# Cross attention in GpSimd's stream: group 1 of the next context is split behind all row sums of head 2

**Profile.** One profiled execution on the slowest core, in us unless ns is written; L12 is line 12 of the kernel. 1 busy time (PEld: TensorE's weight loads), 2 busy tenths in 40 slices (PEclk: granted clock), 3 DMA queues, 4 the chain that ended last, 5 costly groups with the idle time before them and its releaser, 6 DMA issues. The chain is left out here.

```text
span 3007.1 us, 52915 instructions
## 1 busy us (share of the span) xinstructions
PE 2844.3 (95%) x16796; PEld 2596.4 (86%) x16796; DVE 2146.2 (71%) x2655; ACT 1714.4 (57%) x2641; POOL 1579.4 (53%) x1154
## 2 busy tenths in 40 slices
PE   7996989999999999999999999999999999987999
PEld 6775989998989898989999998989898989985877
DVE  4552236888878888888788888878787888883344
ACT  2332345766666666666666766666666666662321
POOL 0002232757574757575675757574757575653230
PEclk9997999999999999999999999999999999997999
DMA  1015661222222222121222222222222131114621
GB/s 61 27 34 182 241 216 38 50 54 48 48 48 48 50 52 60 36 76 41 54 47 52 54 51 47 48 48 48 48 53 58 38 76 38 36 22 136 205 75 49
DMA packets 296441, 202.56 MB, mean 67 GB/s; under 512 B 226700, under 2 KB 266108, under 8 KB 295052
## 3 DMA queue, kind: packets, MB, share of 16 engines
q1 hardware_dynamic: 281216, 163.71, 21.0%
q10 hardware_dynamic: 14172, 32.51, 3.0%
q0 software_dynamic: 816, 3.19, 0.3%
HBM read 145.25 MB, written 50.97 MB: 65 GB/s over the span
## 5 line engine op out<-in xcount | busy, mean ns | idle before, releaser
L953 POOL TENSOR_TENSOR ca_keysum<-ca_keysum,ca_weights 128x448 f32<-128x448 f32 (+1 forms) x704 | 1056.8, 1501 | 60.0 <-POOL ca_keysum L953 0.4
L995 ACT ACTIVATE ca_weights<-ca_bank 128x448 f32<-128x448 f32 (+1 forms) x832 | 449.3, 540 | 301.4 <-PE ca_bank L88 211.3
L1124 DVE TENSOR_TENSOR ca_weights_lo<-ca_weights,ca_weights_hi 128x896 fp32r<-128x896 f32 x384 | 567.4, 1488 | 32.9 <-ACT ca_weights_hi L1013 32.0
L1092 DVE TENSOR_TENSOR ca_keymax<-ca_bank,ca_keymax 128x448 f32<-128x448 f32 (+1 forms) x704 | 437.4, 621 | 129.7 <-ACT ca_weights L995 109.3
L1103 DVE TENSOR_TENSOR ca_weights<-ca_weights,ca_max_wide 128x1792 f32<-128x1792 f32 (+1 forms) x256 | 419.2, 1658 | 77.8 <-PE ca_max_wide L1272 77.8
L950 POOL TENSOR_TENSOR ca_keysum<-ca_weights 128x448 f32<-128x448 f32 x64 | 74.3, 1161 | 755.2 <-ACT ca_weights L1001 753.5
L86 PE MATMUL ca_bank<-split_w_hi,split_ctx_hi 128*128 128x256 f32 x1536 | 440.9, 287 | 3.5 <-DVE ca_keymax L1092 1.1
L88 PE MATMUL ca_bank<-split_w_hi,split_ctx_lo 128*128 128x256 f32 x1536 | 431.3, 281 | 0.0
L87 PE MATMUL ca_bank<-split_w_lo,split_ctx_hi 128*128 128x256 f32 x1536 | 430.1, 280 | 0.0
L1013 ACT ACTIVATE ca_weights_hi<-ca_weights 128x896 fp32r<-128x896 f32 x384 | 364.3, 949 | 73.4 <-PE ca_out L88 58.0
L86 PE MATMUL ca_bank<-split_ctx_hi,split_w_hi 128*128 128x384 f32 (+1 forms) x1024 | 354.8, 347 | 9.5 <-DMA ca_ident<-ident 7.7
(11 more groups left out here) (177 smaller groups left out, 5447.2 us busy)
## 6 DMA issues: line engine op xcount, KB each, us to landing
split_ctx_raw<-ctx SPq DMA_DIRECT2D x45, 768.0 KB, 5.0
q<-qp_q_stage_hi ACTq DMA_DIRECT2D x32, 448.0 KB, 2.5
q<-qp_q_stage_lo ACTq DMA_DIRECT2D x32, 448.0 KB, 2.6
ca_q_hi<-q SPq DMA_DIRECT2D x64, 224.0 KB, 3.3
ca_q_lo<-q SPq DMA_DIRECT2D x64, 224.0 KB, 3.7
ca_inv_wide<-inv SPq DMA_DIRECT2D x64, 224.0 KB, 3.6
oT<-ca_out_stage SPq DMA_DIRECT2D x64, 224.0 KB, 2.8
oe_o_raw<-oT SPq DMA_DIRECT2D x32, 448.0 KB, 3.6
```

Source lines behind the costliest of these rows:

```text
L953: nc.gpsimd.tensor_tensor(su[0:w], su[0:w], pr[0:w, c], ALU.add).then_inc(sum_ok, 1)
L995: nc.scalar.activation(pr[0:w, c], bank[0:w, c % NBANK, 0:NQ], ACT.Copy).then_inc(s_out, 1)
L1092: nc.vector.tensor_tensor(mx[0:w], bank[0:w, c % NBANK, 0:NQ], pr[0:w, 0] if c == 1 else mx[0:w], ALU.max).then_inc(max_ok, 1)
L1124: nc.vector.tensor_tensor(ptl[:, s], pr[:, c:c + 2], pth[:, s].bitcast(F32), ALU.subtract).then_inc(lo_ok, 1)
```

**Timings so far.**

| what | value |
|---|---|
| time, median of 3 | 3004.88 us (3004.42 to 3006.98) |
| profiled execution: its time, its span | 3008.91 us, 3007.1 us |
| PE busy | 2844.3 us (95%) |
| DVE busy | 2146.2 us (71%) |
| ACT busy | 1714.4 us (57%) |
| POOL busy | 1579.4 us (53%) |
| granted TensorE clock, mean | 0.985 |

**Computes.**

```python
hidden_states = jnp.concatenate([context, latents], axis=1)
q = (latents @ Wq).reshape(b, q_len, N_KV_HEADS, N_GROUPS, HEAD_DIM)
k = (hidden_states @ Wk).reshape(b, kv_len, N_KV_HEADS, HEAD_DIM)
v = (hidden_states @ Wv).reshape(b, kv_len, N_KV_HEADS, HEAD_DIM)
scores = jnp.einsum('bqhgd,bkhd->bhgqk', q, k) * scale
attn = jax.nn.softmax(scores.astype(jnp.float32), axis=-1).astype(q.dtype)
out = jnp.einsum('bhgqk,bkhd->bqhgd', attn, v)
```

**Patch.** In the period of head 2, GpSimd's four subtractions of the next context's group 1 move from between the second and the third part of the row sums to behind the fourth. Group 0 stays where it was. The work itself is the same; fifteen sequences have it (all but the last).

```diff
@@ -960,8 +960,8 @@
                         sums(unit, j, part)
                         if j == 2 and not last and part == 1:
                             low_ctx(unit, 0)
-                            low_ctx(unit, 1)
                     if j == 2 and not last:
+                        low_ctx(unit, 1)
                         low_ctx(unit, 2)
```

**After the run.**

| kernel | time, median | range |
|---|---|---|
| before | 3005.93 us | 3004.42 to 3010.11 us |
| after | 2985.61 us | 2984.11 to 2988.4 us |

A forecast was written before the change was run, and what follows sets the result against it. TensorE was taken to bound the loop; 1.38 us saved in each of 15 sequences is 20.7 us, less about 3 us for the late group 3: 3004.9 - 18 = 2987 us, range 2979 to 3005 us.

The forecast's parts named there:

- The mechanism: Period 3: with group 1 moved, sums end ahead of ScalarE's copies, so TensorE's 1.38 us wait for the last maximum goes.
- the gain: Period 3, TensorE's wait for the last key maximum: 1.38 us in each of 15 sequences, 20.7 us.
- what the late load gives back: Context group 3's load, started only after group 1: about 3 us taken off the saving.
- The prediction's reason for a small price: During ScalarE's wait for group 3, TensorE still projects keys of groups 0 to 2, some 10 us, hiding most.
- The way to a slower kernel: Late group 3 delays ScalarE's keys or weights; TensorE loses 2.4 us against 1.4 gained: 3020 us, chance of slower 0.12.

**Why the prediction was right.**

The changed kernel took 2985.6 us where 2987 us had been forecast, within the range of 2979 to 3005 us. The mechanism held. Two terms of the sum were too small, in opposite directions: the gain by 8.1 us and what the late load gives back by 3.9 us. That the sum came within 1.4 us of the result is in part luck.

**The main cause.** GpSimd's last five row sums of head 2 stood behind 12.55 us of context work, and ScalarE's copies of the score chunks 8 to 12 of head 3 waited for them one by one, the first for 1.98 us. From the copy of chunk 7 to that of chunk 12 it took ScalarE 7.45 us before (1140.21 to 1147.66 us) and about 5.1 us after (1138.24 to 1143.3 us), where the copies wait for TensorE alone. The last copies, before and after:

```profile
1147.66 0.53 ACT L995 ACTIVATE ca_weights<-ca_bank 20x448 f32<-20x448 f32 x1 [0.68 <-POOL ca_keysum L953]
```
```profile
1142.72 1.15 ACT L995 ACTIVATE ca_weights<-ca_bank 128x448 f32<-128x448 f32 x2 [0.27 <-PE ca_bank L88]
```

The key maxima follow the copies and TensorE follows the maxima. With group 1 behind the sums period 3, from one turning of the key maxima on TensorE to the next, falls from 37.85 to 35.94 us, 28.8 us over 15 sequences. It is shown from both sides: with group 1's subtractions cut to 8 columns in their old place, so that the sums came earlier and the load of group 3 no later, period 3 fell to 35.91 us and the kernel took 2978.3 us against 3005.1 us; with the load of group 3 delayed and the sums left late, period 3 stayed at 37.84 us and the kernel took 3002.3 us.

**The size of the gain: too small by over a quarter.** The prediction took 1.38 us per sequence, TensorE's wait in front of the turning of the maxima, and made 20.7 us of it. The period shrank by 1.92 us. The rest lies one step earlier: the first key projection of head 3 needs a bank that the maximum of chunk 9 sets free, and that chunk's copy waited for a sum as well. In the timeline of TensorE before, the last matmul of the scores starts at 1144.81 us and the first of the keys at 1145.31 us, and its first matmul takes longer; after, the two follow each other at 0.21 us.

```profile
1144.81 0.37 PE L88 MATMUL ca_bank<-ca_q_hi,ca_k_lo 128*20 128x448 f32 x1
1145.31 0.44 PE L86 MATMUL ca_bank<-split_ctx_hi,split_w_hi 128*128 128x384 f32 x1
1145.59 0.34 PE L87 MATMUL ca_bank<-split_ctx_lo,split_w_hi 128*128 128x384 f32 x1
```
```profile
1142.85 0.37 PE L88 MATMUL ca_bank<-ca_q_hi,ca_k_lo 128*20 128x448 f32 x1
1143.06 0.34 PE L86 MATMUL ca_bank<-split_ctx_hi,split_w_hi 128*128 128x384 f32 x1
1143.23 0.34 PE L87 MATMUL ca_bank<-split_ctx_lo,split_w_hi 128*128 128x384 f32 x1
```

That is 0.29 us in the gap and 0.11 us in the first matmul. The wait at the turning is worth more than its 1.38 us too: the start comes 1.72 us behind the start of the last key matmul before (1149.06 after 1147.34 us) and 0.18 us after (1145.16 after 1144.98 us), 1.54 us. Together 1.94 us. The profile counts a matmul busy to its modelled end, so a gap between starts is longer than the idle time that it lists. The term was read from the longest wait alone; the shorter one stood in the rows of TensorE's weight loads, as 0.60 us behind the same maxima:

```profile
1145.31 0.19 PEld L86 LDWEIGHTS ca_bank<-split_ctx_hi,split_w_hi 128*128 128x128 f32 x1 [0.60 <-DVE ca_keymax L1092]
```

**The give-back: right in kind, 3 us for 7.** The prediction said that group 3 would land near 1153.7 us, that ScalarE would stand for nearly 3 us in front of it, and that about 3 us in all would reach TensorE. It read the landing before from the end of all traffic, about 1148 us, but the loads of the queries are in that traffic; group 3 itself landed at 1147.1 us, 5.5 us after group 1 was done. After the change it again landed 5.5 us after group 1, which is 1152.9 us on the clock of the kernel before (all events after are 1.97 us earlier at this place; below this is called the old clock). In the changed kernel ScalarE stands 2.5 us, and starts group 3 5.7 us behind the turning of the maxima instead of 3.2 us. The 15 periods 0, from this turning to that of the next sequence's head 0, grow from 518.6 to 525.5 us. That the late landing does this was shown by shortening the load in the changed kernel to 48 of its 348 context columns: the periods fell back to 515.9 us and the time to 2978.7 us. Most of it shows at the start of the next sequence, where TensorE waits for the low parts of the keys 10 times for 5.0 us in all, against once for 0.6 us before. The prediction's reason for a small price, ten us of key projections in front of TensorE, is right up to a point: where ScalarE started group 3 only 4.0 us behind the turning, as it did with the late load alone in the old order and with the shortened load in the new one, period 0 did not grow at all; with 5.7 us it did. The reason can be read on ScalarE: before the change it stood 0.72 us behind the rounding of group 3, waiting for TensorE, so a small lag changes nothing. Its first exponentials of head 3 begin 6.1 us behind the turning before the change and in the three kernels whose period 0 did not grow, and 7.8 and 7.9 us in the changed kernel and the one with half the move. The row of ScalarE before the change:

```profile
1154.77 0.49 ACT L985 ACTIVATE ca_k_hi<-ca_bank 128x384 fp32r<-128x384 f32 x1 [0.72 <-PE ca_bank L88]
```

The prediction counted 0.8 us for this, on the old clock, and left out that TensorE itself comes to these exponentials earlier.

**The way to a slower kernel.** It was this same chain at a larger size, 2.4 us lost per sequence. The measured loss is 6.9 us in 15, and it is uneven. In the thirteen periods 0 in which the program jumps back to the head of its loop TensorE has a pause there anyway (13.0 us in all before, 10.3 us after), and they grew by 3.4 us in all, from 451.8 to 455.2 us, 0.26 us each. The first and the last, which have no such jump, grew by 3.4 us together, from 66.9 to 70.3 us, 1.7 us each: not far from the 2.4 us of this way. So the pause seems to hide most of the late landing; this is read from the trace of one execution of each kernel, and no run tested it. A kernel that moved only two of group 1's four subtractions had nearly the same give-back (15 periods 0 of 526.7 us), since its load too starts behind the last of them.

**What GpSimd's work costs.** The prediction let the work on GpSimd be unchanged, with group 1 done at 1147.3 us on the old clock. It was done at about 1145.4 us (half of the row of 7.85 us that begins at 1141.49 us), which is 1147.4 us on the old clock: right. The sums were to start 6.2 us earlier and end near 1143 us; they started 5.1 us and ended 4.1 us earlier, at 1143.5 us on the old clock, which was early enough. One statement was wrong without harm: that group 2 could not begin before 1148.68 us anyway. It began right behind group 1, because ScalarE, no longer held up by the sums, rounded it at 1143.77 us instead of 1148.10 us.

**What stays open.** The stages outside cross attention took 889 to 898 us in the six kernels, though their code is the same. TensorE's pause at the head of the loop's next round is put down to issue in four of the kernels; in the two with the lag of 4.0 us most or all of it is put down to VectorE's low weights instead. No run here tells why, nor why the pause is 8.5 us in all with the late load alone and 13.0 us before. In the profiled executions that shorter pause is the whole of the 4.3 us by which the periods 0 of that kernel are shorter; another 4.9 us lie outside cross attention. Whether the 3 us between the two medians come from these is not shown.

**What to carry to other kernels.**

When one engine serves two consumers in turn, put first what the next engine waits for one piece at a time, and ask of the piece that is put back what it releases; here it released a load, and the load took back a quarter of the gain. A wait for pieces is gone as soon as the pieces come first: half the move brought all of it. Here that bought nothing, 2991.6 us against 2985.6 us for the whole move, because the load is released by the last subtraction and came as late. A late piece costs nothing as long as its consumer would have waited for something else; look for that slack first. To size such a gain, take the change of distance between two fixed events on the bounding engine, not the longest wait in the list.

**What the runs showed of the hardware.**

- **GpSimd's and VectorE's operations slow each other down.** Four subtractions of group 0 took 7.42 us, 1.86 us each, while VectorE was busy for 7.13 us, most of it in its subtractions for the low parts of the weights, and the eight of groups 1 and 2 took 7.85 us, 0.98 us each, while VectorE was busy for 4.56 us with none of these. The Trainium skill, SBUF — State Buffer, section "SBUF: two separate sides", says that an operation of VectorE with two inputs in SBUF and one of GpSimd that reads SBUF exclude each other at a shared pair of ports. These durations agree with it, though no run here tested the rule alone. Moving the work did not save any: group 1's subtractions got shorter, but the five sums, which took their place, rose from 6.08 to 7.09 us, the three rows of groups 0 to 2 and the sums add up to 22.58 us before and 22.36 us after, and VectorE's subtraction for the last chunk of the weights rose from 0.97 to 1.22 us on average. That one took 1.50 us beside a sum of GpSimd's and 0.62 us with GpSimd idle, as in these two rows of the kernel after (GpSimd's sums had ended at 1207.8 us):

```profile
1173.69 1.50 DVE L1119 TENSOR_TENSOR ca_weights_tail<-ca_weights,ca_weights_tail 20x448 fp32r<-20x448 f32 x1
...
1208.00 0.62 DVE L1119 TENSOR_TENSOR ca_weights_tail<-ca_weights,ca_weights_tail 20x448 fp32r<-20x448 f32 x1
```

- **A seventh of the columns did not land in a seventh of the time.** Group 3's load with 48 of 348 context columns released ScalarE 2.7 us after the issue of its last part (1143.64 to 1146.35 us) where the full one took 4.5 us (1146.42 to 1150.90 us). That last part is the sequence's own 56 rows, the same size in both. No load of the raw context landed in less than 2.4 us after its issue; the row of times (min/median/max) of the short kernel:

```profile
DMA to landing us min/median/max: 2.4/4.6/13.6
```

The Trainium skill, DMA: Bandwidth & Descriptors, section "Anatomy of one DMA — SWDGE (gpsimd) path", gives a fixed part of about 2.0 us for a DMA issued by GpSimd; the loads here are issued by SyncE, and the smallest landing time of 2.4 us is near it.
